# Order of the mix rounding, waits per batch, head pieces and bias load in a two-layer adaLN-FFN kernel

### Which function is being tuned?

```python
# layer 0: y = x W^T + b + 2 (x A[slot]) B[slot]      per batch, rank 16
#          logits = y Wr^T; top 2 of 4 experts, softmax gates
#          x1 = x + 4 * sum_e gate_e (y A_e^T) B_e^T
# layer 1: y1 = x1 weight[slot]^T                      per batch, 512 x 512
#          logits = y1 W_gate^T; top 2 of 8 experts, gates normed to sum 1
#          out = x1 + y1 W_base^T + b_base + sum_e gate_e (y1 A_e^T) B_e^T
x = x + _L0_ffn_ref(_L0_cond_ref(x, itok_B_0_23, L0_cond_W, L0_cond_b, L0_cond_lora_As, L0_cond_lora_Bs), L0_ffn_A, L0_ffn_B, L0_ffn_Wr)
x = x + _L1_ffn_ref(_L1_cond_ref(x, itok_B_0_15, L1_cond_weight), L1_ffn_W_base, L1_ffn_b_base, L1_ffn_W_gate, L1_ffn_A, L1_ffn_B)
```

### What does the change do?

ScalarE rounds the tail of `mix1` ahead of its first part. VectorE's subtraction for the tail waits for the first rounding in place of the third, and GpSimd starts its two subtractions after VectorE's. The adapters (`lora`) get a semaphore per batch in place of one per pair, and so do the copies into `left`. The head is loaded in four pieces in place of three, the first one smaller, and one of the eight warm-up matmuls is dropped. The bias of layer 1 is loaded ahead of the first cond weight, and its rounding and subtraction move to an earlier place on ScalarE and VectorE. Half of `q0_batch(3)` moves ahead of `q0_lora(0)`.

```diff
--- before.py
+++ after.py
@@ -30,7 +30,7 @@
     ROUND = [b for b in range(NB) if b not in PLAIN]
     NTH = {b: i for i, b in enumerate(ROUND)}
     NR = NB - 2
-    WARM = 8
+    WARM = 7
     LORA_SCALE = 2.0
     FFN0_SCALE = 4.0
 
@@ -133,8 +133,9 @@
         outB_ps = [bank[4][:, 0:CB], bank[7][:, 0:CB]]
 
         slots_in = sem("slots_in")
-        lora_in = [sem(f"lora_in{j}") for j in range(NP)]
-        HEAD = [(0, C_BASE + D), (C_BASE + D, C_BASE + 3 * D), (C_BASE + 3 * D, C_END)]
+        lora_in = [sem(f"lora_in{b}") for b in range(NB)]
+        HEAD = [(0, C_BASE + D // 2), (C_BASE + D // 2, C_BASE + 2 * D),
+                (C_BASE + 2 * D, C_BASE + 3 * D), (C_BASE + 3 * D, C_END)]
         head_in = [sem(f"head_in{c}") for c in range(len(HEAD))]
         x_in = [sem(f"x_in{j}") for j in range(NP)]
         xn_in = [sem(f"xn_in{j}") for j in range(NP)]
@@ -146,7 +147,7 @@
         warm_zero = sem("warm_zero")
         pads_set = sem("pads_set")
         loraB_pad = sem("loraB_pad")
-        leftA_ready = [sem(f"leftA_ready{j}") for j in range(NP)]
+        leftA_ready = [sem(f"leftA_ready{b}") for b in range(NB)]
         loraB_ready = [sem(f"loraB_ready{u}") for u in range(2)]
         loraq_done = sem("loraq_done")
         own_ready = sem("own_ready")
@@ -207,7 +208,7 @@
         def load_lora(eng, b):
             s = eng.value_load(slots[0:1, b:b + 1], min_val=0, max_val=lora_dram.shape[0] - 1)
             eng.dma_start(lora[:, b], lora_dram[bass.ds(s, 1)].rearrange("s p n -> p (s n)")
-                          ).then_inc(lora_in[b // 2], 16)
+                          ).then_inc(lora_in[b], 16)
 
         @block.sync
         def _(sp):
@@ -244,14 +245,14 @@
             load_lora(sp, 6)
             load_lora(sp, 7)
             load_x(3)
+            sp.wait_ge(pads_set, 7)
+            for row in (U0, U0 + 32):
+                sp.dma_start(biasf[row:row + 1], bias1_dram).then_inc(bias1_in, 16)
             load_cond(0)
             load_cond(1)
             load_mix(0)
             load_mix(1)
             sp.dma_start(up1f[:], up1_dram).then_inc(up1_in, 16)
-            sp.wait_ge(pads_set, 7)
-            for row in (U0, U0 + 32):
-                sp.dma_start(biasf[row:row + 1], bias1_dram).then_inc(bias1_in, 16)
             load_cond(2)
             load_xn(0)
             load_cond(3)
@@ -281,8 +282,9 @@
             nc.gpsimd.memset(hw0Tb[U0:2 * U0].bitcast(fp32), 1.0).then_inc(pads_set, 1)
 
             pool.wait_ge(hw0_ready, 6)
+            pool.wait_ge(mix1_lo[1], 1)
             for c in range(2):
-                pool.wait_ge(mix1_hi, c + 1)
+                pool.wait_ge(mix1_hi, c + 2)
                 half = slice(c * K // 2 * CA, (c + 1) * K // 2 * CA)
                 TT(mix1l[:, half], mix1f[:, half], mix1h[:, half].bitcast(fp32), ALU.subtract).then_inc(mix1_lo[0], 1)
             pool.wait_ge(mix1_lo[0], 2)
@@ -316,19 +318,21 @@
                 act.wait_ge(h0T_done, u + 1)
                 copy(h0T[u][0:ROWS[u]], h0T_ps[0:ROWS[u]]).then_inc(h0T_ready, 1)
 
-            def left_A(j):
-                act.wait_ge(lora_in[j], 32)
-                for c in range(2):
-                    at = slice(0, R) if c == 0 else slice(R + Q0, 2 * R + Q0)
-                    copy(left[:, :, j, at], lora[:, 2 * j + c, 0:K * R].rearrange("p (k r) -> p k r", k=K)
-                         ).then_inc(leftA_ready[j], 1)
+            def left_A(b):
+                act.wait_ge(lora_in[b], 16)
+                at = slice(0, R) if b % 2 == 0 else slice(R + Q0, 2 * R + Q0)
+                copy(left[:, :, b // 2, at], lora[:, b, 0:K * R].rearrange("p (k r) -> p k r", k=K)
+                     ).then_inc(leftA_ready[b], 1)
 
             left_A(0)
+            left_A(1)
             left_fold(0)
-            left_A(1)
+            left_A(2)
+            left_A(3)
             h0_copy(0)
             h0T_copy(0)
-            left_A(2)
+            left_A(4)
+            left_A(5)
 
             def cond_hi(b, half):
                 p = NTH[b] % 2
@@ -391,8 +395,11 @@
             exp0(0)
             act.wait_ge(up0_in, 16)
             copy(up0h[:], up0f[:]).then_inc(up0_hi, 1)
-            left_A(3)
+            left_A(6)
+            left_A(7)
             hw0T_copy(0)
+            act.wait_ge(bias1_in, 32)
+            copy(up0b[U0:2 * U0], biasf[U0:2 * U0]).then_inc(bias1_hi, 1)
             act.wait_ge(up0_lo, 1)
             copy(up0b[0:U0], up0l[0:U0]).then_inc(up0b_lo, 1)
             h0_copy(1)
@@ -403,16 +410,14 @@
             y_copy(0)
             exp0(1)
             yT_copy(0)
+            act.wait_ge(mix1_in[1], 16)
+            mix_hi(slice(K * CA, K * M1))
             act.wait_ge(mix1_in[0], 16)
             mix_hi(slice(0, K // 2 * CA))
             mix_hi(slice(K // 2 * CA, K * CA))
-            act.wait_ge(mix1_in[1], 16)
-            mix_hi(slice(K * CA, K * M1))
             hw0T_copy(1)
             hw0T_copy(2)
             y_copy(1)
-            act.wait_ge(bias1_in, 32)
-            copy(up0b[U0:2 * U0], biasf[U0:2 * U0]).then_inc(bias1_hi, 1)
             act.wait_ge(up1_in, 16)
             copy(up1h[:], up1f[:]).then_inc(up1_hi, 1)
             exp1(0)
@@ -450,14 +455,14 @@
         def _(dve):
             TT = nc.vector.tensor_tensor
             nc.vector.memset(warm[:, 0:P], 0.0).then_inc(warm_zero, 1)
-            dve.wait_ge(head_in[2], 16)
+            dve.wait_ge(head_in[-1], 16)
             nc.vector.tensor_copy(loraB[:, :, BROW[0]:BROW[0] + 2], bias0.rearrange("p (k a) -> p k a", a=1)
                                   .to_broadcast([P, K, 2])).then_inc(loraB_ready[0], 1)
 
             def lora_B(u):
                 b0, b1 = UNIT[u]
-                for j in range(b0 // 2, b1 // 2):
-                    dve.wait_ge(lora_in[j], 32)
+                for b in range(b0, b1):
+                    dve.wait_ge(lora_in[b], 16)
                 at = LB[u] + b0 * R
                 nc.vector.tensor_copy(loraB[:, :, at:at + (b1 - b0) * R].rearrange("p k (b r) -> p k b r", r=R),
                                       lora[:, b0:b1, K * R:].rearrange("p b (k r) -> p k b r", k=K)
@@ -631,6 +636,9 @@
             TT(up0l[0:U0], up0f[0:U0], up0h[0:U0].bitcast(fp32), ALU.subtract).then_inc(up0_lo, 1)
             lora_B(1)
             hw0T_low(0)
+            dve.wait_ge(bias1_hi, 1)
+            at = slice(U0 + 32, 2 * U0)
+            TT(up0b[at], biasf[at], up0b[at].bitcast(fp32), ALU.subtract).then_inc(bias1_lo, 1)
             x1_early(0)
             x1_early(1)
             own(1)
@@ -638,7 +646,7 @@
             cond_lo(1, 1)
             x_lo(1)
             route0(1)
-            dve.wait_ge(mix1_hi, 3)
+            dve.wait_ge(mix1_hi, 1)
             tail = slice(K * CA, K * M1)
             TT(mix1l[:, tail], mix1f[:, tail], mix1h[:, tail].bitcast(fp32), ALU.subtract).then_inc(mix1_lo[1], 1)
             hw0T_low(1)
@@ -647,9 +655,6 @@
             route1(0)
             dve.wait_ge(up1_hi, 1)
             TT(up1l[:], up1f[:], up1h[:].bitcast(fp32), ALU.subtract).then_inc(up1_lo, 1)
-            dve.wait_ge(bias1_hi, 1)
-            at = slice(U0 + 32, 2 * U0)
-            TT(up0b[at], biasf[at], up0b[at].bitcast(fp32), ALU.subtract).then_inc(bias1_lo, 1)
 
             for b in range(1, NB - 2):
                 if b > 1 and b + 2 in ROUND:
@@ -688,8 +693,8 @@
                 mm(bank[5][:, 0:P], warm[:, 0:P], warm[:, 0:P], start=True, stop=True)
 
             def fold_chunk(kf):
-                pe.wait_ge(head_in[(0, 1, 1, 2)[kf]], 16)
                 for kc in range(K):
+                    pe.wait_ge(head_in[0 if kf == 0 and kc < 2 else max(kf, 1)], 16)
                     last = mm(fold_ps[kc // 2][:, kc % 2], base0[:, kf, kc * P:(kc + 1) * P], probe0[:, kf],
                               start=kf == 0 and kc % 2 == 0, stop=kf == K - 1, skip_group_check=True)
                     if kf == K - 1 and kc % 2:
@@ -700,7 +705,7 @@
                 at = slice(0, R + Q0) if b % 2 == 0 else slice(R, R + Q0 + R)
                 to = slice(0, R + Q0) if b % 2 == 0 else slice(R + Q0, W0)
                 pe.wait_ge(x_in[b // 2], 16)
-                pe.wait_ge(leftA_ready[b // 2], 2)
+                pe.wait_ge(leftA_ready[b], 1)
                 for k in ks:
                     pe.wait_ge((left_rest if u else left_first)[k // 2], 1)
                     last = mm(q0_ps[u][:, (b - UNIT[u][0]) // 2, to], xT[:, b, k], left[:, k, b // 2, at],
@@ -877,8 +882,10 @@
             q0_batch(2, range(0, 2))
             h0_transpose(0)
             q0_batch(2, range(2, 4))
+            q0_batch(3, range(0, 2))
             q0_lora(0)
-            for b in range(3, 6):
+            q0_batch(3, range(2, 4))
+            for b in range(4, 6):
                 q0_batch(b)
             hw0_transpose(0)
             q0_batch(6)
```

### Where does the old version spend its time?

How to read it: one execution, slowest core, us unless ns; L and a number is a source line. 1 busy time by engine, 2 the same in 40 slices (tenths; PEclk the granted TensorE clock), 3 DMA queues, 4 the chain that set the end, 5 groups by cost and what they waited for, 6 DMA issues and landing times.

```text
span 95.3 us, 1680 instructions
## 1 busy us (share of the span) xinstructions
PE 89.6 (94%) x566; PEld 79.4 (83%) x566; DVE 61.7 (65%) x172; ACT 39.0 (41%) x79; POOL 8.4 (9%) x15
## 2 busy tenths in 40 slices
PE   5999899999997699999999999999999999999970
PEld 5999889954864695699899889989988998999960
DVE  0004048357978786899995989678678774358460
ACT  0054243158299262802950781474178013231200
POOL 7400000000019920000000000000000000000000
PEclk9999999999999999999999999999999999999999
DMA  3999999999999920079964810100020020020006
GB/s 28 360 357 330 391 398 414 415 418 427 405 425 418 402 112 3 0 241 392 313 268 165 347 48 0 75 35 0 0 110 0 7 110 0 0 110 3 0 9 211
DMA packets 5774, 18.46 MB, mean 194 GB/s; under 512 B 644, under 2 KB 1924, under 8 KB 4742
## 3 DMA queue, kind: packets, MB, share of 16 engines
q1 hardware_dynamic: 4180, 16.20, 44.6%
q10 hardware_dynamic: 1586, 2.16, 6.3%
HBM read 16.26 MB, written 2.10 MB: 193 GB/s over the span
## 4 chain that ended last, share of the span: by engine, by line
PE 89%; DVE 4%; ACT 3%; issue 1%
PE bank L842 8%; PE bank L844 8%; PE bank L843 8%; PE bank L706 8%; PE bank L766 7%; PE bank L779 6%; PE bank L786 5%; PE bank L688 4%; PE bank L693 4%; PE bank L836 4%; PE bank L782 3%; ACT mix1h L360 3%; PE bank L789 2%; PE bank L755 2%; DVE mix1l L643 2%; PE bank L756 2%
## 5 line engine op out<-in xcount | busy, mean ns | idle before, releaser
L566 DVE TENSOR_TENSOR cond1l<-cond1f,cond1h 128x1024 fp32r<-128x1024 f32 x12 | 14.5, 1222 | 3.3 <-ACT cond1h L340 3.3
L842 PE MATMUL bank<-mix1h,yTh 128*128 128x256 f32 (+1 forms) x52 | 16.2, 312 | 0.0
L844 PE MATMUL bank<-mix1h,yTl 128*128 128x256 f32 (+1 forms) x52 | 16.1, 309 | 0.0
L843 PE MATMUL bank<-mix1l,yTh 128*128 128x256 f32 (+1 forms) x52 | 16.0, 308 | 0.0
L340 ACT CAST cond1h<-cond1f 128x1024 fp32r<-128x1024 f32 x12 | 12.6, 1047 | 0.3 <-DMA cond1f<-cond_dram 0.3
L381 ACT ACTIVATE ex<-lg,top 128x8 f32<-128x8 f32 x8 | 2.4, 301 | 22.6 <-DVE top L502 22.6
L843 PEld LDWEIGHTS bank<-mix1l,yTh 128*128 128x128 f32 x52 | 9.8, 189 | 0.0
L842 PEld LDWEIGHTS bank<-mix1h,yTh 128*128 128x128 f32 x52 | 9.8, 189 | 0.0
L844 PEld LDWEIGHTS bank<-mix1h,yTl 128*128 128x128 f32 x52 | 9.8, 188 | 0.0
L706 PE MATMUL bank<-left,xT 128*128 128x84 f32 x64 | 8.1, 276 | 0.3 <-issue 0.3
L706 PEld LDWEIGHTS bank<-left,xT 128*128 128x128 f32 x64 | 7.6, 191 | 0.7 <-issue 0.5
(11 more groups left out here) (100 smaller groups left out, 176.7 us busy)
## 6 DMA issues: line engine op xcount, KB each, us to landing
cond1f<-cond_dram SPq DMA_DIRECT2D x8, 1024.0 KB, 7.6
xT<-xT_dram SPq DMA_DIRECT2D x4, 512.0 KB, 5.6
xn<-xn_dram SPq DMA_DIRECT2D x4, 512.0 KB, 9.3
out_dram<-out_sb ACTq DMA_DIRECT2D x7, 256.0 KB, 2.0
mix1f<-mix_dram SPq DMA_DIRECT2D x1, 784.0 KB, 10.3
head<-head_dram SPq DMA_DIRECT2D x1, 512.0 KB, 4.4
mix1f<-mix_dram SPq DMA_DIRECT2D x1, 512.0 KB, 11.1
head<-head_dram SPq DMA_DIRECT2D x1, 392.0 KB, 3.5
```

The source lines that it names most:

```text
L566: TT(cond1l[p][:, ks], cond1f[b % 3][:, ks], cond1h[p][:, ks].bitcast(fp32), ALU.subtract).then_inc(cond1_lo, 1)
L842: mm(ps, yTh[b % 2][:, k], h[:, k], start=k == 0, stop=False, skip_group_check=True)
L843: mm(ps, yTh[b % 2][:, k], l[:, k], start=False, stop=False, skip_group_check=True)
L844: return mm(ps, yTl[b % 2][:, k], h[:, k], start=False, stop=k == K - 1, skip_group_check=True)
```

### How long did it take before?

| | before |
|---|---|
| time, median of 3 runs | 97.37 us (97.28 to 97.41) |
| the profiled execution's own time | 97.07 us |
| its span | 95.3 us |
| TensorE matmul busy | 89.6 us (94%) |
| VectorE busy | 61.7 us (65%) |
| ScalarE busy | 39.0 us (41%) |
| GpSimd busy | 8.4 us (9%) |
| granted TensorE clock, mean | 1.000 |
| chain that ended last | PE 89%, DVE 4%, ACT 3%, issue 1% |

### Faster or slower?

Change in run time: +7.6%.

| | before | after |
|---|---|---|
| time, median | 97.33 us (97.28 to 97.41, 4 executions) | 105.78 us (104.63 to 107.0, 4 executions) |
| profiled execution, its span | 97.07 us, 95.3 us | 106.74 us, 105.0 us |
| TensorE matmul busy | 89.6 us | 100.9 us |
| VectorE busy | 61.7 us | 61.7 us |
| chain that ended last, share of TensorE | 89% | 96% |

The ratio of the times is 1.0759, 95% interval 1.0734 to 1.0785.

What follows compares the result with a forecast made beforehand. TensorE was taken to set the end, with 89% of the chain of waits and one long gap in the middle. Sum: 97.37 - 1.36 - 0.1 = 95.9 us, between 95.4 and 96.5 us.

Steps and rivals of the forecast that it cites:

- The mix tail is slow because of GpSimd beside it; 1.36 us go, and 0.1 more.: Middle, layer 0 update: without GpSimd VectorE's tail ends near 29.3, not 31.07; TensorE's 1.36 us wait goes, 0.1 from steps ahead.
- GpSimd's later end meets no reader, and the bias work fits into idle stretches.: GpSimd ends about 1.2 us later, near 34 plus 1.0 for its copy, before readers near 38; bias work costs nothing.
- The head pieces and the dropped matmul take away some of the waits in front, and little of that reaches the end.: Front, with waits by batch: most of 0.33 us before batch 2 and some 0.2 us of the fold go; little reaches the end.
- It would be slower, 97.6 us, if the extra piece and the bias issues delay the second cond weight.: Slower case, chance 0.03: second cond weight about 1 us late, hw0 and all behind it later, tail still 2.17 us.

### Why was the prediction wrong?

The prediction was 95.9 us; the changed kernel took 105.78 us. The main cause is the load of the head in four pieces. With the four pieces and the fold's waits for them put alone into the kernel before, five of six executions took 105.45 to 107.82 us; with these alone undone in the changed kernel, four of six took 95.32 to 95.99 us. With the four pieces in the kernel before, TensorE had done the work ahead of x at 9.0 us and stood 2.38 us for the first x, until 11.42 us; in the changed kernel with three pieces and eight warm-up matmuls it went on at 9.18 us. The granted clock fell to 0.50, 1.2 in place of 2.4 GHz, some 0.3 us after that wait. What follows is layer 0's long row of narrow products, and they stayed at the lower level for some 17 us, until shortly before the products of layer 1.

That is one of two ways to the same loss. TensorE starts at the lower level, and now and then the clock fails to rise ahead of the fold (the first products, on the head); then layer 0 runs slowly from its first product and there is no wait for x, as in the changed kernel's profile (0.217 us for each fold instruction in place of 0.122). For executions without a trace I take this from a listed clock of about 1.0 beside a time near 107 us. Counted so, it happened with seven warm-up matmuls in 3 of 10 executions with three head pieces and in 2 of 4 with four, and with eight in 4 of 49 with three pieces (3 of them in the unchanged kernel) and in 2 of 16 with four. So the dropped matmul probably makes it more frequent, but the executions are few, and no run shows that it caused the loss in a given one: seven were mostly enough in the kernel before, 97.24 to 97.38 us in three of four.

Of the changed kernel's four executions two are of the second kind. The other two, at 104.63 and 104.82 us, have a listed clock of 0.917, like those with the fall behind a wait; neither of them has a trace, so for them the fall is inferred. With sixteen warm-up matmuls in the changed kernel none of twelve executions was long: in the one with a trace the pace was up when the fold began, and x had landed when TensorE came to it.

The Trainium skill, in "TensorE: Matmul & The Clock Gate", section "What's actually happening", has 1.2 GHz as TensorE's default and 2.4 GHz as what activity releases; the traces agree in having two levels, with fold instructions of 0.217 us at one level and 0.122 us at the other.

Point by point:

- *The mix tail is slow because of GpSimd beside it; 1.36 us go, and 0.1 more.* Right: with the mix part alone the subtraction took 1.22 us in place of 2.17, and the kernel 95.77 us beside 97.45, 1.7 us less. GpSimd lost as much as VectorE: its two halves took 1.86 and 2.84 us beside VectorE's subtraction, 1.87 us each behind it. The Trainium skill's "GPSIMD Engine Reference", section "1. Specifications", says that GpSimd shares its SBUF interfaces with VectorE and contends with VectorE instructions that have two SBUF inputs; these subtractions agree.
- *GpSimd's later end meets no reader, and the bias work fits into idle stretches.* Right: the whole change without its head part, with eight warm-up matmuls, took 95.93 us. There GpSimd ended at 33.65 us, and TensorE's one wait past the warm-up that the trace shows was 0.16 us, for the first x. The 95.93 us beside 95.77 with the mix part alone also show that the waits by batch and the bias moves brought nothing clear at the end, as forecast.
- *The head pieces and the dropped matmul take away some of the waits in front, and little of that reaches the end.* This is the step that failed. I priced the head pieces and the dropped matmul as a small gain or nothing, and the pace of the narrow products as fixed. In their place the runs show the extra piece bringing a wait of 2.38 us into TensorE and layer 0 at the lower clock; in the changed kernel's profile, where the clock hadn't risen, the first product of layer 1 came 11.15 us later. The warm-up's 128-column products at 0.22 us each, beside layer 1's 512-column ones at 0.44, already showed the other level before the change.
- *It would be slower, 97.6 us, if the extra piece and the bias issues delay the second cond weight.* That an extra piece can delay a transfer was right; the transfer and the size were not. It was the first x, with no bias issue moved, and the fall of the clock behind it made some 9 us (106.2 us with the head part alone, beside 97.19) of a wait of 2.38.

What stays open: why x lands up to 2.4 us later when it is issued only 0.47 us later (3.97 in place of 3.50 us). In the four traces with four pieces and this order of loads it landed at 10.0 to 11.4 us, in five with three pieces at 9.0 to 9.4 us. In the latest of these the core's DMA moved 299 GB/s between 5 and 9 us, in the kernel before 338, which shows slower transfers but not why. The four pieces were not tried apart from the fold's finer waits; the changed kernel with sixteen warm-up matmuls has both and shows no loss of pace. That the wait makes the clock fall is argued from its order in the traces: in a kernel with x loaded sooner, waits of 0.58 us for the head and 1.77 us for an adapter came in its place, and the clock fell again, 1.5 us after the second. No run has such a wait with three pieces. Nor do the runs show why the clock rises in one execution and not in the next of the same kernel; in one of six executions with the head part alone (98.83 us, listed clock 1.0) it seems not to have fallen.

### What carries over to other kernels?

Where a long row of short products follows a brief warm-up, the pace of TensorE is itself something that a change can lose: before work is moved ahead of it, or a transfer is split, ask whether TensorE will stand idle there, and price that idle time also with the whole row at the lower clock, not with its own length alone. Not every wait costs that: here one of 2.38 us ahead of the row had the fall behind it, one of 1.36 us in the middle of the kernel before had not. Read the mean duration of one product beside the granted clock, and time such a kernel in many executions, as most of a few may happen to be short. A part that wins by itself (here the mix order, 1.7 us) can be hidden entirely by one that was thought to be free.

### What did the runs show of the hardware?

- The same kernel took two times some 11 us apart, from one execution to the next: the unchanged one 36 times near 97.3 us and 3 times near 108.3 us.
- The granted clock read 1.00 over 22 us in which products took 418 ns in place of 280 ns. The Trainium skill's "TensorE: Matmul & The Clock Gate", section "Seeing it yourself", warns that the trace's events for the clock can be unreliable; this trace agrees.
- TensorE ran through layer 0 at either level: in the changed kernel some 26 us without a gap at the lower one (4.22 to 30.71 us, but for the last few products), in the kernel before at the higher one.
- In the kernel before TensorE stood 1.36 us in the middle of its work, and the granted clock read 1.00 in the 4 us behind, with the products at their pace of layer 0 (0.12 us apart). With the head in four pieces it stood 2.38 us, and the clock read 0.50 from 0.3 us after.
